# Token blocks of a grouped expert layer turned by the load instead of by TensorE and VectorE

### What is the reference?

```python
logits = xt @ Wr + br
top_p, top_idx = jax.lax.top_k(jax.nn.softmax(logits, axis=-1), 2)
xn = layernorm(xt)                                   # 8192 tokens of 128
h = gelu(einsum('end,edh->enh', xn * ln_g + ln_b, W1) + b1)   # 128 -> 512
y = einsum('enh,ehd->end', h, W2) + b2               # 512 -> 128
out = x + sum over the two chosen experts of weight * y
```

### What was edited?

SyncE's block load becomes a transposing transfer that writes the turned block straight into `bT`, which now has six buffers; `blk`, the four transposes with `turn_rows`, and the copy with `turn` are gone. `up` waits for the transfer itself, and the buffer is free when `up` is done. Since the rows of the block now lie in order, the id of row `a * 128 + p` goes with partition p, so the id load reads in that order.

```diff
-        blk = take(NB * HALVES * W_ROW).rearrange("p (k w) -> p k w", k=NB)
-        bT = take(2 * UNIT).bitcast(F16).rearrange("p (k w) -> p k w", k=2)
+        bT = take(NB * UNIT).bitcast(F16).rearrange("p (k c w) -> p k c w", k=NB, c=2)
...
-                    sp.wait_ge(blk_T[k], done(k, UNROLL))
-                sp.dma_start(blk[:, k, :], pool[bass.ds(row, UNIT), :].rearrange("(p a) w -> p (a w)", p=P)
-                             ).then_inc(blk_in[k], 16)
+                    sp.wait_ge(up_done[k], done(k, UNROLL))
+                sp.dma_start_transpose(bT[:, k], pool[bass.ds(row, UNIT), 0:D].bitcast(F16)).then_inc(bT_in[k], 16)
...
-                                 pool[bass.ds(row, UNIT), W_ID:W_ID + 1].bitcast(U32).rearrange("(p a) w -> p a w", p=P)
+                                 pool[bass.ds(row, UNIT), W_ID:W_ID + 1].bitcast(U32).rearrange("(a p) w -> p a w", p=P)
...
-            def turn(k, done):
-
-                n = slot(k, -1)
-                if done(k, 1) is not None:
-
-                    ve.wait_ge(up_done[slot(k, 1)], done(k, 1))
-                ve.wait_ge(blk_T[n], done(k, -1))
-                ve.tensor_copy(bT[:, n % 2, :], bank[6 + n % 2][:, 0:UNIT].bitcast(F16)).then_inc(bT_ready[n], 1)
...
-            def turn_rows(n, loaded):
-
-                pe.wait_ge(blk_in[n], loaded)
-                for part in range(2):
-                    for a in range(HALVES):
-                        w = a * W_ROW + part * D // 2
-                        o = (part * HALVES + a) * P // 2
-                        mm = pe.transpose(bank[6 + n % 2][:, o:o + P // 2].bitcast(F16),
-                                          blk[:, n, w:w + D // 2].bitcast(F16), ident16[:, :])
-                mm.then_inc(blk_T[n], 1)
...
-                pe.wait_ge(bT_ready[k], done(k, 0))
+                pe.wait_ge(bT_in[k], done(k, 0, 16))
...
-                                       bT[:, k % 2, xa * UNIT:(xa + 1) * UNIT], start=(m == 0), stop=(m == 2))
+                                       bT[:, k, xa, :], start=(m == 0), stop=(m == 2))
```

More of the change, by code:

```diff
@@ L303, in build @@
         weights_ready = sem("weights_ready")
-        blk_in = [sem(f"blk_in{k}") for k in range(NB)]
-        blk_T = [sem(f"blk_T{k}") for k in range(NB)]
+        bT_in = [sem(f"bT_in{k}") for k in range(NB)]
         ids_in = [sem(f"ids_in{k}") for k in range(NB)]
-        bT_ready = [sem(f"bT_ready{k}") for k in range(NB)]
         up_done = [sem(f"up_done{k}") for k in range(NB)]
@@ L1121, in _ @@
             ve.wait_ge(b2_in, 16)
-            ve.wait_ge(blk_T[0], 1)
-            ve.tensor_copy(bT[:, 0, :], bank[6][:, 0:UNIT].bitcast(F16)).then_inc(bT_ready[0], 1)
             def units(u, k, done):
@@ L1127, in units @@
                     output_first(u, k, 3, done)
-                if not (isinstance(u, int) and u == NU - 1):
-                    turn(k, done)
                 if done(k, 1) is not None:
@@ L1357, in down @@
                 mm.then_inc(down_done[n], 1)
-            turn_rows(0, 16)
             held = {}
             def units(u, k, done):
-                if not (isinstance(u, int) and u == NU - 1):
-                    turn_rows(slot(k, -1), done(k, -1, 16))
                 if k == 0:
```

### Where does the old version spend its time?

How to read it: one execution, slowest core, us unless ns; L and a number is a source line. 1 busy time by engine, 2 the same in 40 slices (tenths; PEclk the granted TensorE clock), 3 DMA queues, 4 the chain that set the end, 5 groups by cost and what they waited for, 6 DMA issues and landing times.

```text
span 445.2 us, 10973 instructions
## 1 busy us (share of the span) xinstructions
PE 307.4 (69%) x2726; PEld 267.0 (60%) x2727; DVE 346.6 (78%) x889; ACT 298.0 (67%) x607; POOL 290.5 (65%) x302
## 2 busy tenths in 40 slices
PE   0465066996779041399799999999999999960000
PEld 0443054894666031178689999999999999950000
DVE  6666956724178599369799999999999999980995
ACT  2475295537900472188699999999999999950853
POOL 2025777777777778757777787777777777773000
PEclk9999999957585555599999999999999999995555
DMA  6898111111111211445443333333333333213999
GB/s 184 221 333 239 48 56 48 56 53 48 55 52 49 63 43 48 150 102 124 113 96 93 95 97 96 104 92 91 84 96 94 79 89 75 61 44 100 353 369 312
DMA packets 73554, 51.24 MB, mean 115 GB/s; under 512 B 26829, under 2 KB 68125, under 8 KB 73526
## 3 DMA queue, kind: packets, MB, share of 16 engines
q1 hardware_dynamic: 64886, 34.06, 29.2%
q0 software_dynamic: 8640, 16.87, 11.7%
HBM read 28.56 MB, written 23.14 MB: 116 GB/s over the span
## 4 chain that ended last, share of the span: by engine, by line
PE 56%; DVE 21%; SPq 7%; issue 5%; DMA 5%; ACT 4%; POOL 1%; POOLq 0%; DVEq 0%; ACTq 0%
PE bank L1325 18%; PE bank L1343 12%; PE bank L1348 6%; PE bank L1220 4%; PE bank L1307 3%; PE bank L1229 3%; DVE res L1156 3%; DVE stats L859 3%; PE bank L1248 2%; DMA shared<-picked 2%; DVE res L1161 2%; PE bank L1198 2%; PE bank L1187 2%; PE bank L1206 1%; PE bank L1207 1%
## 5 line engine op out<-in xcount | busy, mean ns | idle before, releaser
L567 POOL DMA_INDIRECT picked<-shared,kept x142 | 157.1, 1107 | 43.6 <-issue 43.3
L517 POOL DMA_INDIRECT pool<-rows,pos x128 | 129.1, 1009 | 64.2 <-issue 37.2
L685 ACT ACTIVATE shared<-bank,b1T,scl 128x256 f32<-128x256 f32 x284 | 136.9, 562 | 18.0 <-PE bank L1325 12.0
L1343 PE MATMUL bank<-w2p,shared 128*128 x568 | 105.3, 273 | 2.3 <-DVE shared L1093 2.3
L1325 PE MATMUL bank<-shared,w1p 128*128 128x256 f16 x852 | 106.4, 275 | 0.5 <-ACT shared L685 0.4
L1093 DVE SCALAR_TENSOR_TENSOR shared<-shared,scl 128x1024 f16<-128x1024 f32 x71 | 90.7, 1278 | 0.4 <-ACT shared L693 0.3
L1348 PE MATMUL bank<-w2p,shared 128*128 x568 | 89.8, 219 | 0.0
L1325 PEld LDWEIGHTS bank<-shared,w1p 128*128 x852 | 80.3, 98 | 10.6 <-issue 1.8
L1220 PE MATMUL bank<-ident,xt 128*128 128x128 f32 x64 | 22.8, 460 | 58.1 <-ACT xt L609 58.0
L1343 PEld LDWEIGHTS bank<-w2p,shared 128*128 128x128 f16 x568 | 55.5, 98 | 8.5 <-issue 2.9
L1348 PEld LDWEIGHTS bank<-w2p,shared 128*128 128x128 f16 x568 | 55.5, 98 | 1.7
(11 more groups left out here) (195 smaller groups left out, 376.0 us busy)
## 6 DMA issues: line engine op xcount, KB each, us to landing
shared<-pool SPq DMA_DIRECT2D x71, 129.0 KB
shared<-picked SPq DMA_DIRECT2D x16, 512.0 KB, 6.7
res<-in_x_dram SPq DMA_DIRECT2D x8, 512.0 KB, 6.3
out_dram<-res SPq DMA_DIRECT2D x16, 256.0 KB, 6.0
picked<-shared,kept POOLq DMA_INDIRECT x142
w1f<-in_L_ffn_W_dram SPq DMA_DIRECT2D x1, 2048.0 KB, 10.8
w2f<-in_L_ffn_W_dram SPq DMA_DIRECT2D x4, 512.0 KB, 10.2
pool<-rows,pos POOLq DMA_INDIRECT x128, 2.3
```

The lines of the kernel that those rows point to most:

```text
L517: po.indirect_dma_start(pool, bass.IndirectOffsetOnAxis(ap=pos[:, g, b, which:which + 1], axis=0), rows[:, g, b, :], None).then_inc(landed ...
L567: po.indirect_dma_start(picked, bass.IndirectOffsetOnAxis(ap=kept[:, n, a:a + 1], axis=0), ob[:, n, a, :], None, bounds_check=2 * N - 1, o ...
L685: ins = act.activation(hf[:, k % 2, c * UNIT:(c + 1) * UNIT], bank[2 * (k % 2) + c // 2][:, (c % 2) * UNIT:(c % 2 + 1) * UNIT], ACT.Gelu, ...
L1343: return pe.matmul(o[:, a * UNIT:(a + 1) * UNIT], hp[:, n % 3, 0, s], w2p[:, bass.ds(w + 2 * c * P, 2 * P)], start=(c == 0 and a == 0), st ...
```

### How fast was the old version?

| | before |
|---|---|
| median of 3 runs (lowest, highest) | 451.05 us (449.53, 451.74) |
| profiled execution: time / span | 446.93 us / 445.2 us |
| busy: PE / PEld / DVE / ACT / POOL | 69% / 60% / 78% / 67% / 65% |
| first and last block load issued | 183.0 us, 381.3 us |
| granted TensorE clock, mean | 0.852 |
| DMA queue of SyncE: packets, MB, share of 16 engines | 64886, 34.06, 29.2% |

### Did it help?

Change in run time: +6.7%.

The kernel after takes 481.0 us (median of 4 runs, 479.16 to 482.69); the kernel before, beside it, 451.35 us. The ratio is 1.0665, with a 95% interval of 1.0616 to 1.0714: 6.7% slower, about 30 us. They differ by more than the medians do, since the profiled execution of before took 446.93 us and that of after 482.69 us.

What follows compares the result with a forecast made beforehand. SyncE's issue of the transposing loads was taken to become the limit at about 3.9 us per unit: 10 early units at 1.1 us and 61 later at 1.0 us more, about 72 us, thus 451 + 72 = 523 us, range 462 to 610 us.

Steps and rivals of the forecast that it cites:

- TensorE sets the pace of the loop before and SyncE comes close behind: Steady expert loop before: TensorE busy 60.00 of 60 us, about 2.86 us a unit; SyncE's block loads every 2.83 us.
- SyncE would become the limit: Expert loop after: SyncE needs about 3.9 us per unit, TensorE idles a quarter of the time, no saved time comes back.
- SyncE's time for a unit, put at 3.9 us: Expert loop after: SyncE's sequence per unit, with about 1.1 us more issue for the transposing load than now.
- SyncE's own time before was taken as 2.83 us: Steady loop before: SyncE's block loads follow each other every 2.83 us (219.96 to 222.79), so it is nearly full.
- The added issue was put at 1.1 us: SyncE's block load: 512 to 1024 pieces at 0.22 us per 128 more, 1.0 to 1.9 us of issue.
- The id load was left as it was: SyncE's id load in each unit: issue of 256 pieces takes 0.57 us; the forecast names no change to it.
- a deep lead in blocks hides latency but not a slower rate: Block loads of the expert loop: six blocks loaded ahead can't absorb slower issue, so nothing of the saved time comes back.
- the padded early units would lose 1.1 us each: Early loop, while padding is sent and SyncE sets 3.63 us a unit: 10 units lose 1.1 us each.
- a fall of TensorE's clock could add to the loss: Expert loop after: with TensorE idle a quarter of the time, its clock could fall and add loss; no size given.
- The strongest way to the other side: Transposing load issued as fast as the plain one, period falls to ScalarE's: about 445 us; faster by over 0.5% given 0.10.
- the 0.1 us at most that was read from ScalarE's busy time: Steady loop: ScalarE needs about 2.65 us a unit plus two handovers, so the period falls 0.1 us at most, 6 us in all.
- TensorE's part of the turning was put at 0.28 us a unit: Four removed turning matmuls: 28.1 us of busy time over 71 units, about 0.28 us of TensorE's period for each.

### Why the prediction missed

**The main cause.** A transposing transfer costs SyncE 1.22 us of issue where the plain one cost 0.34 us. SyncE's serial sequence of two register reads, two transfers and the gaps between them thereby grew beyond what TensorE needs for a unit, and became the pace of the loop: 3.32 us a unit, where TensorE had set 2.85 us. With the load alone made plain again the kernel took 443.4 us against 481.0 us. With the transposing load alone put into the kernel before it took 495.8 us against 451.0 us.

- **That TensorE sets the pace of the loop before and SyncE comes close behind: right.** From 240 to 360 us the chain of what ended last is TensorE's alone before, and SyncE's after. Before, a unit took TensorE 2.85 us and SyncE about 2.70 us of its own.
- **That SyncE would become the limit, so that the saved TensorE and VectorE work brings nothing back: right.** TensorE is busy 52.0 us in 60 instead of 60.0 us. With the id loads and their register reads taken out of SyncE's sequence and the transposing loads kept, the kernel took 439.4 us: less than before, as soon as SyncE's sequence is short enough.
- **That the time would be 523 us, 72 us more: wrong; it was 481.0 us, 30 us more.** The direction held and the size didn't. The term that was mis-sized is SyncE's time for a unit, put at 3.9 us and measured at 3.32 us. Three steps in it failed, all to the same side:
  - *SyncE's own time before was taken as 2.83 us, from two loads that far apart.* One interval of an engine that isn't the limit can hold a wait for others. Over 58 intervals the mean is 2.78 us, and without the waits that the profile records, 4.8 us in all, about 2.70 us: some 0.13 us too much in the sum.
  - *The added issue was put at 1.1 us, from 0.22 us for 128 more pieces between the plain load and the id load.* It is 0.88 us (1.22 less 0.34), 0.22 us less, and the reasoning behind it was wrong too. With half the transposed bytes and 256 fewer packets the issue was still 1.13 us. The 0.22 us weren't a price of the number of pieces either: the id load with the same 256 words in another order fell from 0.57 to 0.38 us.
  - *The id load was left as it was.* The diff changes its order, and that gives 0.19 us a unit back. With the old order kept, and TensorE's turning with it, the transposing load made 495.8 us, 14.8 us more than the kernel after.
  
  By the measured terms: 2.70 + 0.88 - 0.19 = 3.39 us; the mean over the later units is 192.8 / 58 = 3.32 us. A part of the 0.07 us between them is a register move of 0.03 us, with the gap beside it, that the plain load had in front of it and the transposing one hasn't.
- **That a deep lead in blocks hides latency but not a slower rate: right for the rate, but the end was left out.** The kernel before used its last block 10.1 us after issuing its load; after, it is used 3.2 us after, and from the last load to the end it takes 56.9 us instead of 63.8 us. These 6.9 us come back once, not per unit.
- **That the padded early units would lose 1.1 us each:** the one compared lost 0.64 us (4.27 us instead of 3.63 us), as the added 0.88 us and the 0.19 us given back lead one to expect.
- **That a fall of TensorE's clock could add to the loss: nothing shows that it did.** From 240 us to the last products the granted clock was 1.00, the 2.4 GHz level, in both kernels, though TensorE was idle an eighth of the time after. In the early units it was lower after than before (0.78 against 0.87 from 183 to 213 us, 0.90 against 1.00 from 213 to 240 us). The chain of what ended last holds no TensorE work there in the kernel after, only SyncE's and, up to the first load, the end of the sorting transfers.
- **The strongest way to the other side, about 445 us if the transposing load were issued as fast as the plain one: near to what a plain load gave.** With it the kernel took 443.4 us, at 2.71 us for a unit. The relief of TensorE was thus worth 0.14 us a unit, not the 0.1 us at most that was read from ScalarE's busy time, and SyncE's loads, every 2.71 us too, left little room for more. TensorE's part of the turning was put at 0.28 us a unit, for which no row gives the working: the four transposes take 0.22 us in TensorE's chain before (7.8% of 120 us over 42 units), and its undisturbed unit falls from 2.85 to 2.63 us.

### What carries over to other kernels?

An engine that only issues transfers has a time for each step of the loop, like any other: add up its issues, register reads and gaps over many steps, and take off its recorded waits. Both a single interval (2.83 us) and the shortest one (2.5 us) miss the 2.70 us that this gives here. Moving work from TensorE to "the transfer" moved it here to the engine that issues it; with TensorE's turning at 0.22 us a unit and 0.88 us more of issue, it pays only where that engine has the time to spare or gets it. The Trainium skill, "DMA: Bandwidth & Descriptors", section "Rules for kernel authors", says that spreading transfers over several issuing engines brings no bandwidth and only saves sequencer issue time. That is the very thing short here: with the id load and its register read gone from SyncE, and the same transposing transfers, the kernel took 439.4 us. No run gives the id loads to another issuing engine, so what that would cost there stays open.

### What did the runs show of the hardware?

- The issue of a transposing transfer hardly depends on the length of its rows: 1.22 us (median) for 256 rows of 512 bytes, 1.13 us for 256 rows of 256 bytes. No run has another number of rows.
- The issue of a plain transfer depends on its shape more than on its bytes: 0.34 us for 128 pieces of 1,032 bytes, 0.56 us for two 512-byte rows per partition. For the 256 id words it is 0.57 us where neighbouring rows go to one partition, and 0.38 us where neighbouring rows go to neighbouring partitions.
- The profile's count of bytes read from HBM leaves transposing reads out: it fell from 28.56 to 19.18 MB, while SyncE's queue moved 34 MB in both kernels. With the load alone made plain again it was 28.49 MB.
